# Seven block products in place of eight for W1 and w_fc in a transformer layer on 8 cores

## What was changed

W1 and FC take two slabs at a time as a 2x2 block product: the rows of A are the two slabs, its columns the two halves of the model width, and the columns of B are two halves of 256 tokens. Four sums of weight blocks (S1 to S4) and four of token blocks (T1 to T4) let seven block products stand for eight. A pair of W1 slabs takes 84 matmuls of 256 columns where it took 48 of 512, a pair of FC slabs 56 where it took 32 of 512, beside four of 256 for the side path where it had two of 512. ScalarE copies partial products out of PSUM, VectorE adds them up, and then the function and the split follow.

The weight sums of W1 are made in the first preparation loop: per token tile VectorE makes four sums, and ScalarE and VectorE split seven blocks of 128x512 in three output buffers, where they split two slabs of 128x1024. Those of FC are made after the ternary weights. The token sums are made by VectorE before each W1 and FC stage. Ternary w_fc is now made over the first three stages, ternary w_proj in the two W2 stages of group 1.

```diff
+BLOCKS = ["A11", "A12", "N22", "S1", "S3", "S2", "S4"]
+PLACE = {"A11": 0, "S1": 1, "S3": 2, "A12": 3, "S2": 4, "S4": 5, "N22": 6}
...
+STEPS = {"W1": NF, "FC": NF, "W2": 16, "PJ": 8}
+SLOTS = {"W1": 2 * NF, "FC": NF, "W2": 16, "PJ": 8}
...
+FC_STEPS = ([(0, i) for i in range(6, 32, 2)] + [(1, i) for i in (0, 1, 3, 4, 6, 7, 9, 10, 12, 13)]
+            + [(2, i) for i in (0, 1, 2, 4, 5, 7, 8, 10, 12)])
...
+        BOUT = [Rb(10240 + 512 * j, 512) for j in range(3)]
...
+        def token_block(k, name, l, c):
+            g = STAGES[k][1]
+            if name in ("B11", "B12", "T1", "B21", "B22"):
+                hf = 0 if name in ("B11", "B21") else 256
+                up = 4 if name in ("B21", "B22") else 0
+                return T4[:, l, c + up, g * GS + hf:g * GS + hf + 256]
+            cg = comb_group(k)
+            n = ("T2", "T3", "T4").index(name)
+            if cg is None:
+                return Rb(4096 + 1024 * n).rearrange("p (l c t) -> p l c t", l=2, c=4)[:, l, c]
+            return T4[:, l, c + (0, 0, 4)[n], cg * GS + (0, 256, 0)[n]:cg * GS + (256, 512, 256)[n]]
...
+            def store_blocks(s, j0, j1):
+                for j in range(j0, j1):
+                    n = NB * s + j
+                    sy.wait_ge(b_split, n + 1)
+                    sy.dma_start(out=w1s_d[s, :, PLACE[BLOCKS[j]]], in_=BOUT[n % 3]
+                                 ).then_inc(b_out[n % 3], 16)
...
             for s in range(NT):
-                slabs = [n for n, sl in enumerate(SLABS) if sl[2] == s]
-                for n in slabs[:2]:
-                    next_slab(n)
+                store_blocks(s, 0, 3)
                 if s + 2 < NT:
                     sy.wait_ge(z_lo, s + 3)
                     transpose_z(s + 2)
                 if s + 3 < NT:
                     load_x(s + 3)
-                for n in slabs[2:]:
-                    next_slab(n)
+                store_blocks(s, 3, NB)
+                if s + 1 < NT:
+                    load_pair(s + 1)
+                    load_wq(s + 1)
+                else:
+                    load_w2(0)
...
+            def block_product(k, dst, name, weights, start=False):
+                for w, l in weights:
+                    for c in range(4):
+                        ins = t.matmul(dst, w[:, c * 128:(c + 1) * 128],
+                                       token_block(k, name, l, c), start=start, stop=False,
+                                       skip_group_check=True)
+                        start = False
+                return ins
+            def main_half(k, i):
+                kind, g, h, ns = STAGES[k]
+                m, M = i // 2, pair0(k) + i // 2
+                b0, b1 = 4 * (k % 2) + 2 * (m % 2), 4 * (k % 2) + 2 * (m % 2) + 1
+                X, Y = bank(b0)[:, 0:256], bank(b0)[:, 256:512]
+                W, Z = bank(b1)[:, 0:256], bank(b1)[:, 256:512]
+                def slot(e):
+                    n = RING0[k] + (4 * m if kind == "W1" else 2 * m) + e
+                    t.wait_ge(ring_in[n % NR], 16 * (n // NR + 1))
+                    return RINGb[n % NR]
+                def of_w1(buf, b):
+                    hi, lo = buf[:, b * 1024:b * 1024 + 512], buf[:, b * 1024 + 512:b * 1024 + 1024]
+                    return (hi, 0), (hi, 1), (lo, 0)
+                def of_fc(buf, b):
+                    w = buf[:, b * 512:(b + 1) * 512]
+                    return (w, 0), (w, 1)
+                if i % 2 == 0:
+                    if m >= 2:
+                        t.wait_ge(sum_ok, 2 * (M - 2) + 2)
+                    elif k == 0:
+                        t.wait_ge(p_ev, 2 * (NT - 2) + 2 * m + 2)
+                    else:
+                        t.wait_ge(half_ev, HALF0[k - 2] + 2 * m + 2)
+                        if k - 1 in T2_STAGE:
+                            t.wait_ge(t2_ok, T2_STAGE[k - 1] + 1)
+                        if k == 3:
+                            t.wait_ge(fc_ot, NF)
+                        if k == PJ_STAGE + 2:
+                            t.wait_ge(pj_ot, 32)
+                    if m == 0:
+                        if kind == "W1":
+                            t.wait_ge(te_hi, NT + 1 + 4 * g + 4)
+                            t.wait_ge(te_lo, NT + 1 + 4 * g + 4)
+                        else:
+                            wait_z1(t, g)
+                    if kind == "W1":
+                        s0 = slot(0)
+                        block_product(k, X, "B11", of_w1(s0, 0), start=True)
+                        if m == 0:
+                            t.wait_ge(comb_ok, 16 * (MAIN0[k] // NF + 1))
+                        block_product(k, Y, "T1", of_w1(s0, 1)).then_inc(pe_step, 1)
+                        s1 = slot(1)
+                        block_product(k, Z, "T3", of_w1(s1, 0), start=True)
+                        block_product(k, W, "B21", of_w1(s1, 1)).then_inc(pe_step, 1)
+                    else:
+                        s0 = slot(0)
+                        u0, u1 = s0[0:96, 1536:1664], s0[0:96, 1664:1792]
+                        block_product(k, X, "B11", of_fc(s0, 0), start=True)
+                        if m == 0:
+                            t.wait_ge(comb_ok, 16 * (MAIN0[k] // NF + 1))
+                        block_product(k, Y, "T1", of_fc(s0, 2)).then_inc(pe_part, 1)
+                        block_product(k, Z, "T3", of_fc(s0, 1), start=True)
+                        t.matmul(Z, u1, T2[0:96, 256:512], start=False, stop=False,
+                                 skip_group_check=True)
+                        t.matmul(W, u0, T2[0:96, 0:256], start=False, stop=False,
+                                 skip_group_check=True)
+                        block_product(k, W, "B21", of_fc(slot(1), 0)).then_inc(pe_part, 1)
+                elif kind == "W1":
+                    s2 = slot(2)
+                    t.wait_ge(part_ok, 2 * M + 1)
+                    block_product(k, X, "T2", of_w1(s2, 0))
+                    block_product(k, Y, "B22", of_w1(s2, 1)).then_inc(pe_step, 1)
+                    s3 = slot(3)
+                    t.wait_ge(part_ok, 2 * M + 2)
+                    block_product(k, Z, "T4", of_w1(s3, 0)).then_inc(pe_step, 1)
+                else:
+                    s0, s1 = slot(0), slot(1)
+                    u0, u1 = s0[0:96, 1536:1664], s0[0:96, 1664:1792]
+                    t.wait_ge(part_ok, 2 * M + 1)
+                    t.matmul(Y, u0, T2[0:96, 256:512], start=False, stop=False,
+                             skip_group_check=True)
+                    block_product(k, X, "T2", of_fc(s1, 1))
+                    block_product(k, Y, "B22", of_fc(s1, 2))
+                    t.wait_ge(part_ok, 2 * M + 2)
+                    t.matmul(Z, u1, T2D[0:96, :], start=False, stop=False,
+                             skip_group_check=True).then_inc(pe_step, 1)
+                    block_product(k, Z, "T4", of_fc(s1, 3)).then_inc(pe_step, 1)
...
+            def blocks_hi(s, j0, j1):
+                for j in range(j0, j1):
+                    n = NB * s + j
+                    nm = BLOCKS[j]
+                    if j < 3:
+                        a.wait_ge(w1_in[j // 2], 16 * (s + 1))
+                    else:
+                        a.wait_ge(b_sum, 4 * s + j - 2)
+                    if n >= 3:
+                        a.wait_ge(b_out[n % 3], 16 * (n // 3))
+                    else:
+                        a.wait_ge(pw_split, 2 * ND)
+                    a.activation(BOUT[n % 3][:, 0:512], WB[nm], AF.Identity,
+                                 scale=-1.0 if nm == "N22" else 1.0).then_inc(b_hi, 1)
...
+                blocks_hi(s, 0, 3)
                 if s + 2 < NT:
                     z_affine(s + 2)
+                blocks_hi(s, 3, NB)
...
+            def parts_1_5(k, m):
+                M = pair0(k) + m
+                if STAGES[k][0] == "W1":
+                    a.wait_ge(pe_step, RING0[k] + 4 * m + 1)
                 else:
-                    a.wait_ge(fcs_out[m % 2], 16 * NF // 2)
-                a.copy(OUTT[m % 2], bankb((2 if m < 16 else 4) + m % 2)).then_inc(pj_ot, 1)
+                    a.wait_ge(pe_part, 2 * fc_pairs(k, m) + 1)
+                if M:
+                    a.wait_ge(sum_ok, 2 * M)
+                a.copy(PT15, bank(4 * (k % 2) + 2 * (m % 2))).then_inc(part_ok, 1)
+            def part_7(k, m):
+                if STAGES[k][0] == "W1":
+                    a.wait_ge(pe_step, RING0[k] + 4 * m + 2)
+                else:
+                    a.wait_ge(pe_part, 2 * fc_pairs(k, m) + 2)
+                a.copy(PT7, bank(4 * (k % 2) + 2 * (m % 2) + 1)[:, 256:512]).then_inc(part_ok, 1)
+            def function(k, i):
+                w = MAIN0[k] + (i ^ 1)
+                a.wait_ge(sum_ok, w + 1)
+                buf = TMP[i % 2]
+                if STAGES[k][0] == "W1":
+                    a.activation(buf, buf, AF.Gelu, bias=b1c[:, i:i + 1]).then_inc(tmp_ok, 1)
+                else:
```

(177 more changed lines are left out.)

535 lines of the change are left out of this document (276 added, 259 removed).

## What the kernel has to compute

```python
attn_out = _layernorm(ctx @ Wo + bo + x, g1, be1)
h = _gelu(attn_out @ W1 + b1)
out = _layernorm(h @ W2 + b2 + attn_out, g2, be2)
...
def _bitlinear(x, w_latent):
    scale = clip(mean(abs(w_latent), axis=1, keepdims=True), 1e-05, None)
    tern = clip(round(w_latent / scale), -1.0, 1.0)
    return x @ (tern * scale).T
h = _bitlinear(x, w_fc) + gate * (x @ v.T @ fast_b.T @ u.T)
r = maximum(h, 0.0)
return _bitlinear(r * r, w_proj)
```

## The kernel as it stood

| what | value |
|---|---|
| time, median of 3 runs | 3144.42 us (3131.21 to 3156.34) |
| the profiled execution's own time | 3166.2 us |
| its span on the slowest core | 3164.7 us |
| PE busy (matmul) | 3057.5 us, 97% |
| PEld busy (weight load) | 1433.8 us, 45% |
| DVE busy | 1203.7 us, 38% |
| ACT busy | 704.9 us, 22% |
| PE share of the chain that ended last | 88% |
| DVE cast of 128x512 float32 to bf16, high part of the hidden values, mean | 427 ns |
| store of a split W1 slab (512 KB), issue to landing, median | 4.5 us |

### Its profile

One profiled execution on the slowest core, in us unless ns is written; L12 is line 12 of the kernel. 1 busy time (PEld: TensorE's weight loads), 2 busy tenths in 40 slices (PEclk: granted clock), 3 DMA queues, 4 the chain that ended last, 5 costly groups with the idle time before them and its releaser, 6 DMA issues.

```text
span 3164.7 us, 39840 instructions; the slowest of 8 cores (3120.4 to 3164.7 us)
## 1 busy us (share of the span) xinstructions
PE 3057.5 (97%) x14599; PEld 1433.8 (45%) x14882; DVE 1203.7 (38%) x1798; ACT 704.9 (22%) x1060; POOL 175.1 (6%) x244
## 2 busy tenths in 40 slices
PE   5999989988899999999999999999999999999998
PEld 2454544444454444444444444444444444444443
DVE  5555455577766444421162121106212200631311
ACT  4333245532255211110041011003101100320310
POOL 0000000011100000100010000001000000100000
PEclk9999998899999999999999999999999999999999
DMA  7655376687777886543253332335333333432322
GB/s 201 173 153 160 110 190 138 154 182 175 210 242 237 220 238 177 156 129 120 94 144 104 115 117 100 116 100 142 109 110 123 101 104 113 136 113 89 109 89 83
DMA packets 252878, 449.21 MB, mean 142 GB/s; under 512 B 124288, under 2 KB 140800, under 8 KB 252688
## 3 DMA queue, kind: packets, MB, share of 16 engines
q1 hardware_dynamic: 237600, 396.17, 44.0%
q0 software_dynamic: 14592, 50.34, 5.1%
q10 hardware_dynamic: 496, 0.15, 0.0%
HBM read 353.78 MB, written 76.55 MB: 136 GB/s over the span
## 4 chain that ended last, share of the span: by engine, by line
PE 88%; DMA 5%; DVE 3%; issue 2%; ACT 1%; SPq 1%; another core or an unknown queue 0%; POOL 0%; DVEq 0%; ACTq 0%; POOLq 0%
PE ps L715 20%; PE ps L571 15%; PE ps L722 14%; PE ps L762 7%; PE ps L761 7%; PE ps L760 7%; PE ps L766 7%; PE ps L765 6%; DMA R<-w 2%; DMA R<-wpj 1%; PE ps L580 1%; PE ps L725 1%; PE ps L660 1%; PE ps L834 0%; PE ps L835 0%
## 5 line engine op out<-in xcount | busy, mean ns | idle before, releaser
L715 PE MATMUL ps<-T,R 128*128 128x512 bf16 x3005 | 668.4, 380 | 4.9 <-ACT R L998 1.2
L571 PE MATMUL ps<-H,T 128*128 128x512 bf16 x2162 | 477.2, 381 | 3.1 <-issue 0.4
L715 PEld LDWEIGHTS ps<-T,R 128*128 128x128 bf16 x3072 | 299.7, 98 | 356.7 <-issue 5.4
L722 PE MATMUL ps<-T,R 128*128 128x512 bf16 x2007 | 455.4, 379 | 2.3
L760 PE MATMUL ps<-R,H 128*128 128x512 bf16 x999 | 378.6, 379 | 3.4 <-ACT R L998 1.7
L762 PE MATMUL ps<-R,H 128*128 128x512 bf16 x1004 | 380.5, 379 | 1.2
L761 PE MATMUL ps<-R,H 128*128 128x512 bf16 x1001 | 379.4, 379 | 1.4 <-issue 0.2
L766 PE MATMUL ps<-R,H 128*128 128x512 bf16 x952 | 360.8, 379 | 2.1 <-issue 0.5
L765 PE MATMUL ps<-R,H 128*128 128x512 bf16 x927 | 351.3, 379 | 0.4
L571 PEld LDWEIGHTS ps<-H,T 128*128 128x128 bf16 x2208 | 216.2, 98 | 256.5 <-issue 5.1
L1416 DVE CAST H<-R 128x512 bf16<-128x512 f32 x256 | 109.3, 427 | 528.8 <-ACT R L1013 344.8
(11 more groups left out here) (141 smaller groups left out, 2258.9 us busy)
## 6 DMA issues: line engine op xcount, KB each, us to landing
R<-w1s SPq DMA_DIRECT2D x128, 512.0 KB, 3.6
R<-w2s SPq DMA_DIRECT2D x128, 512.0 KB, 3.3
R<-fcs SPq DMA_DIRECT2D x128, 288.0 KB, 2.8
R<-pjs SPq DMA_DIRECT2D x64, 512.0 KB, 3.3
R<-x SPq DMA_DIRECT2D x32, 512.0 KB, 6.1
R<-w1t SPq DMA_DIRECT2D x32, 512.0 KB, 6.0
w1s<-R SPq DMA_DIRECT2D x32, 512.0 KB, 4.5
R<-w SPq DMA_DIRECT2D x32, 512.0 KB, 5.8
```

The source lines that it names most:

```text
L571: ins = t.matmul(bank(b), T4[:, l, k, ts], wslab(w, k)[:, cols], start=(pi == 0 and k == 0), stop=(pi == 2 and k == ND - 1))
L715: ins = t.matmul(bank(b), slot[:, o:o + 128], T4[:, l, c, gcols], start=(pi == 0 and c == 0), stop=(pi == 2 and c == ND - 1))
L722: t.matmul(bank(b), slot[:, c * 128:(c + 1) * 128], T4[:, l, c, gcols], start=(l == 0 and c == 0), stop=False)
```

## On the chip

Slower: a run takes 10.7% more time than it did.

The changed kernel takes 3488.18 us, the kernel before, run beside it, 3150.38 us: a ratio of 1.1066, 95% interval 1.102 to 1.1112. It is slower by a tenth.

A forecast was written before the change was run, and what follows sets the result against it. The prediction took TensorE to bound the kernel where the change acts. Its terms, -64 (W1) + 45 (FC) + 90 (V and K loop) + 15 (small costs), summed to +86 us, giving 3230 us, range 3090 to 3310 us.

The forecast's parts named there:

- W1 keeps 64 us: W1 stages: half-size matmuls save 85 us, ternary work in the first stage eats its 21 us, leaving 64 us saved.
- FC costs 45 us more: FC stages: a serial ScalarE and VectorE chain plus layer-norm steps in three stages cost 45 us more, not 58 less.
- with overlaps: FC's chain of copies, functions, splits and sums: about 7.7 us per pair, against 6.5 us of matmuls after, 7.35 before.
- The V and K loop, 90 us: V and K loop: the seventh block's store wait, sums and splits delay K; 6 us per tile net, 90 us in all.
- Small costs, 15 us: Token sums in the third loop and transpositions left in W2 add 15 us.
- The way to the other side: Whole kernel: stores land early, chains hide behind TensorE; 143 us saved less 30, 3030 us; over 1% faster given 0.2.

## Review

### Why the prediction was wrong

The direction was right, and so were two mechanisms: a wait for a store in the V and K loop, and a serial chain in FC. The size was not: 3230 us (3090 to 3310) was forecast and 3488.18 us measured. Two terms carry most of the miss. The V and K loop was put at 90 us and cost 175. Its wait for the store was priced too low: the store was not only issued late, it also landed late. Token sums and the transpositions of ternary weights left in W2 were put at 15 us together, and the two W2 stages with ternary work in them took 99.5 us more.

The main cause of the outcome is the V and K loop, 175 of the 312.5 us by which the profiled span grew. Its period per token tile rose from 22.5 to 34.8 us, and TensorE idled 151.8 us in it for the normalised K. With nothing changed but the stores of three weight blocks issued ahead of a transposition and a load, the loop took 497.6 in place of 576.7 us. With, on top of that, the sums and splits of the four summed blocks over 8 columns in place of 512, it took 427.3 us. The kernel before took 401.7 us. So the late store is the largest part, 79 us, and the added work on VectorE and ScalarE the next, 70 us.

Term by term:

- **W1 keeps 64 us.** For groups 1 to 3, which were to bring all of it, the trace shows 44.4 us. A matmul of 256 columns starts every 109 ns against 216, as assumed, so 1344 of them need 146.5 us, and the stages took 157.6, 152.1 and 152.2: the forecast halved 0.222 us, a busy mean nearly 3% above the 216 ns, and left no room for waits. W1 of group 0 was taken as even, and cost 25.8 us more: TensorE waited there 26.1 us for ternary weights and 12.1 us for the first token sums; no run took these away.
- **FC costs 45 us more.** It cost 68.6 us more. The chain was sized well: 7.7 us per pair of slabs forecast, 7.67 us measured in the stage without layer norm. That agreement owes something to luck, since "with overlaps" was never worked out. Without the relu the pair took 6.56 us and that stage 111.9 in place of 125.3 us, which shows the chain as the cause. The layer-norm steps were the part too small. The stage without them cost 7.8 us more than before; the three with them 16.0, 16.6 and 28.2. Every fourth pair there, beside a layer-norm step, took over 11 us. FC of group 0 has 12 us beyond the others, 10.0 of them in one wait for ScalarE's copy.
- **The V and K loop, 90 us.** The mechanism was as described: the seventh weight block waits for the store of the fourth, and K is late. The term was mis-sized, 6 us per tile against 12.3 measured. K's delay was put at some 8 us for the store, the sums and the splits together, and the net loss at 6. The only prices named for the store's wait were what stands ahead of it, 1.93 us for a transposition and 1.00 us for a load. The store was indeed issued some 3 us late, but it then took 6.0 us to land where it takes 2.05 us when issued ahead of them, and ScalarE waited 9.62 us for it, more than the whole 8. In one tile followed through the trace K's delay is 14.0 us: z's low part starts 11.8 us after V is taken up, where it was 9.0, for the sums and splits ahead of it, and from there the second half of K ends 13.1 us later in place of 1.95. Less the 2.1 us by which K was early in the kernel before that is 11.9 us, of which TensorE's idle time shows 10.5. A further 1.8 us per tile is the clock: after 10.5 us without work TensorE's granted clock was 0.50, the level of 1.2 GHz, and the K-V product took 3.76 in place of 1.95 us. The tile's period was 36.2 us, the median 34.8.
- **Small costs, 15 us.** This is the step that failed outright: it took the ternary weights' move as a few transpositions and gave no price to what waits for them. W2 of group 0 took 63.5 us more and W2 of group 1 36.0 us more, 99.5 us together. In the first, TensorE's time for transpositions even fell, to 13.6 us (w_fc) from 19.2 (w_proj). But ScalarE writes the transposed w_fc blocks of a pair of slabs into one pair of buffers and waited 136.2 us for the stores of the pair before, and TensorE waited 46.2 us for the ternary slab behind them. With those stores issued two steps earlier in that stage, it took 219 us in place of 248.7. In the second, the 256 transpositions of w_proj, which before ran in W2 of group 0, take 19.7 us, with waits of 15.4 us for VectorE; no run took these away. The token sums in the output loop cannot be read off the slowest cores, as the Q and output loops took 436.7 us before and 425.0 after; against the quieter cores of the kernel before (398 to 406 us) they may cost some 20 us.

The sum with the measured terms (V and K loop, W1 and W2 of group 0, W1 of the others, W2 of group 1, FC, Q and output loops) is 175.0 + 25.8 + 63.5 - 44.4 + 36.0 + 68.6 - 11.7 = 312.8 us, against 312.5 between the spans of the two profiled executions. What of W2 of group 0 beyond the 30 us is waiting elsewhere and what is the lower granted clock (0.87 there, 1.00 before) was not separated.

The way to the other side, stores that land early and chains that hide, would have needed the loop at 402 us and FC at 105: the loop came to 427 only with most of the sums' and splits' work left out.

### What to carry to other kernels

Fewer multiplications are worth only what the other engines can follow: here 12.5% fewer matmul columns in two products saved 44 us where TensorE was the limit and cost 369 (175.0 + 25.8 + 63.5 + 36.0 + 68.6) where sums, splits and stores came into a loop or a chain. When a buffer is reused within one loop turn, follow its store through the in-order issuing queue and add what stands ahead of it, not only the time to issue it but what it does to the landing. Compare the serial chain of one turn (copy, function, split, sum) with TensorE's time for that turn, and count what else is placed on the same engines in that stage.

### What the runs showed of the hardware

Idle TensorE costs twice: after 10.5 us without matmuls the granted clock was 0.50, the level of 1.2 GHz, over the next 3.4 us and 0.98 in the 10.5 us behind them. In the kernel with the three stores issued early, in eleven tiles after 4.0 to 4.7 us without matmuls, the K-V product still took 3.5 to 3.76 us; in the one with short sums and splits as well, after 1.1 to 1.8 us, it took 2.02, and without idle time 1.95 us. Over the whole loop the granted clock was 0.85 with the waits, 0.91 with half of them gone, and 0.97 with nearly all gone.

A store of 256 KB landed 2.05 us after its issue when it was issued ahead of a transposition and a 512 KB load, and 5.1 us after it when issued behind them (medians over 16 tiles).

Each matmul had its own load of 128x128 weights. The loads took 98 to 100 ns, the matmuls of 256 columns beside them started every 109 ns, and those of 512 columns every 216 ns.
